# The router behind the last attention group: normalised rows made earlier, logits with the tokens stationary

**Profiler page.** The page is one execution under the profiler, slowest core; times in us unless marked ns, Lnnn a source line. Parts: engine busy times, 40 slices in busy tenths (PEclk is TensorE's granted clock), DMA queues, the critical chain, the costliest instruction groups (busy, mean ns, idle before and its releaser), DMA issues. The chain is left out here.

```text
span 1682.9 us, 23648 instructions
## 1 busy us (share of the span) xinstructions
PE 1439.8 (86%) x7010; PEld 1135.7 (67%) x7019; DVE 1042.2 (62%) x2143; ACT 774.0 (46%) x1483; POOL 569.6 (34%) x584
## 2 busy tenths in 40 slices
PE   1448686778999999999987999999999975299995
PEld 0226464556788888888865888888888863278884
DVE  6887777544566666666666666666666667863331
ACT  1435353543554545545454555545454535353432
POOL 1133334324323333332331333332334210165553
PEclk9769798989999999999999999999999997599998
DMA  4210100010000000001002000000000019136564
GB/s 175 83 42 15 49 12 0 0 60 19 25 20 19 31 12 31 19 31 41 19 13 82 20 12 31 19 31 12 19 31 12 1 30 382 56 74 121 100 111 64
DMA packets 56302, 81.08 MB, mean 48 GB/s; under 512 B 3440, under 2 KB 32624, under 8 KB 56256
## 3 DMA queue, kind: packets, MB, share of 16 engines
q1 hardware_dynamic: 47520, 60.07, 10.3%
q0 software_dynamic: 8736, 20.45, 6.7%
HBM read 61.90 MB, written 18.61 MB: 48 GB/s over the span
## 5 line engine op out<-in xcount | busy, mean ns | idle before, releaser
L665 POOL TENSOR_SCALAR probs<-probs,row_sum_inv 128x512 f32<-128x512 f32 x256 | 176.2, 695 | 462.0 <-DVE row_sum_inv L1392 462.0
L954 ACT ACTIVATE probsT_hi<-ps 128x512 fp32r<-128x512 f32 x256 | 150.7, 590 | 239.3 <-PE ps L1869 239.3
L927 ACT ACTIVATE probs<-masked_scores,neg_max 128x512 f32<-128x512 f32 x256 | 184.7, 722 | 31.0 <-DVE neg_max L1373 29.8
L1404 DVE TENSOR_TENSOR probsT_lo<-ps,probsT_hi 128x512 fp32r<-128x512 f32 x256 | 176.6, 690 | 30.5 <-ACT probsT_hi L954 27.1
L1373 DVE CUSTOM_DVE_ANT_0 masked_scores<-ps,penalty 128x512 f32<-128x512 f32 x256 | 174.9, 684 | 31.0 <-DVE x_tok L1434 14.8
L1869 PE MATMUL ps<-ident,probs 128*128 128x128 f32 x1024 | 154.0, 273 | 1.8 <-DVE probsT_lo L1404 1.0
L1869 PEld LDWEIGHTS ps<-ident,probs 128*128 128x128 f32 x1024 | 128.1, 141 | 35.6 <-POOL probs L665 1.3
L1434 DVE SCALAR_TENSOR_TENSOR x_tok<-ps,y_gate,x_tok 128x512 f32<-128x512 f32 x128 | 96.1, 751 | 63.8 <-PE ps L1710 62.0
L1420 DVE TENSOR_TENSOR oT_lo<-ps,oT_hi 128x512 fp32r<-128x512 f32 x64 | 44.3, 692 | 139.8 <-ACT oT_hi L966 139.8
L1708 PE MATMUL ps<-kT_hi,qT_hi 128*128 128x512 f32 x256 | 110.1, 430 | 6.9 <-DVE neg_max L1373 3.9
L1708 PE MATMUL ps<-xT_hi,wq_hi 128*128 128x512 f32 x256 | 111.5, 435 | 0.4 <-PE ps L1731 0.4
(11 more groups left out here) (321 smaller groups left out, 3417.8 us busy)
## 6 DMA issues: line engine op xcount, KB each, us to landing
wq_raw<-in_L_xattn_Wq SPq DMA_DIRECT2D x16, 512.0 KB, 3.2
wo_raw<-in_L_xattn_Wo SPq DMA_DIRECT2D x16, 512.0 KB, 3.2
x_tok<-in_x SPq DMA_DIRECT2D x4, 1024.0 KB, 6.9
gate_up<-in_fside_BxS2xS SPq DMA_DIRECT2D x4, 1024.0 KB, 5.1
out_y<-x_tok SPq DMA_DIRECT2D x4, 1024.0 KB, 9.1
expert_raw<-in_L_ffn_gate_w SPq DMA_DIRECT2D x8, 512.0 KB, 7.4
expert_raw<-in_L_ffn_up_w SPq DMA_DIRECT2D x8, 512.0 KB, 8.0
expert_raw<-in_L_ffn_down_w SPq DMA_DIRECT2D x8, 512.0 KB, 9.1
```

What stands on the lines that cost most here:

```text
L665: ins = G.tensor_scalar(pr[h][:, i, :], pr[h][:, i, :], rinv[h][:, i:i + 1], 1.0, ALU.mult, ALU.mult)
L927: A.activation(pr[h][:, i, :], sm[i][:, :], ACT.Exp, bias=nbias[h][:, i:i + 1], scale=-1.0, accum_out=rsum[h][:, i:i + 1]).then_inc(s_exp[ ...
L954: A.activation(pTh[:, i, :], ps[:, 2 + i % 2, :], ACT.Copy).then_inc(s_pth, 1)
L1404: V.tensor_tensor(pTl[:, i, :], ps[:, 2 + i % 2, :], F32R_AS_F32(pTh[:, i, :]), ALU.subtract).then_inc(s_ptl[i % 2], 1)
```

**Old kernel.**

- time, median of 3 runs: 1685.47 us (1683.37 to 1686.76)
- the profiled execution's own time: 1684.66 us
- its span: 1682.9 us
- TensorE busy: 1439.8 us, 86%
- VectorE busy: 1042.2 us, 62%
- ScalarE busy: 774.0 us, 46%
- GpSimd busy: 569.6 us, 34%
- mean granted TensorE clock: 0.944 of full speed
- last add of attention starts: 1382.41 us
- plan's first instruction on VectorE starts: 1432.50 us
- first transposes of gathered rows start: 1468.03 us

**Task.**

```python
x = x + tanh(g_xattn[1]) * attention(layernorm(x), ctx, mask, Wq, Wk, Wv, Wo)
h = layernorm(x)                                   # (4, 512, 512)
var = mean(h * h, axis=-1, keepdims=True)
router_in = norm_w * (h * rsqrt(var + 1e-6))
logits = router_in @ router_w.T                    # 8 experts
topw, topi = top_k(softmax(logits), 2)
topw = topw / sum(topw)
# each token through its 2 experts: (silu(h @ gate) * (h @ up)) @ down
x = x + tanh(g_ffn[1]) * sum(topw * expert_out) * 4
```

**Change tried.** Statistics of batches 0 to 2 are put into units 0 to 2 of the last attention group; one square root covers the three. The rows of batches 0, 1 and 2 are normalised in units 2 and 3, and batch 0 is turned before the last projection. The statistics of batch 3 are taken between its additions. The transposed tokens become the stationary operand of the logits (128 x 128), the moving one is the high and low router weights side by side (16 columns, then 8 with the low part of the tokens), and the results lie with tokens on partitions: the copy and the small transposes back are gone, and VectorE adds the two halves. ScalarE squares run apart from the batches, into SBUF instead of PSUM. The first two stores of normalised rows stand ahead of the expert weights, the last two behind batch 1's share of them. VectorE's wait for GpSimd's constants moves behind the router. Each split of expert 3 and later stands one place later on ScalarE.

```diff
     xns.close()
 
     pr_ = ExitStack()
-    rwh = buf(pr_, "router_hi", [P, DT, NE], FP32R)
-    rwl = buf(pr_, "router_lo", [P, DT, NE], FP32R)
+    dxn_first = buf(pr_, "d_x_normed0", [P, TT, D], FP32)
+    rwc = buf(pr_, "router_hi_lo", [P, DT, 2 * NE], FP32R)
...
                     store_x(b)
             with sp.Fori(bp, NG) as g:
                 load_group(bp * NG + g, g)
+        def store_normed(b):
+            sp.wait_ge(s_dxn, b + 1)
+            sp.dma_start(normed_rows[b * S:(b + 1) * S, :].rearrange("(n p) d -> p n d", p=P),
+                         dxn[b][:, :, :]).then_inc(s_xst, 16)
+
+        store_normed(0)
+        store_normed(1)
         sp.wait_ge(s_yadd[1], LEAD + 2 * 2 * NG * 2)
         for b in range(B):
             for e in range(2 * b, 2 * b + 2):
                              down_w[e, :, :].rearrange("(n p) f -> p n f", p=P)).then_inc(s_wraw[e], 16)
             if b < 2:
                 store_x(2 + b)
-            sp.wait_ge(s_dxn, b + 1)
-            sp.dma_start(normed_rows[b * S:(b + 1) * S, :].rearrange("(n p) d -> p n d", p=P),
-                         dxn[:, b * TT:(b + 1) * TT, :]).then_inc(s_xst, 16)
+            if b == 1:
+                store_normed(2)
+                store_normed(3)
...
             act.wait_ge(s_var, n + 1)
             A.activation(std[:, :], mv[:, :, 1], ACT.Sqrt, bias=eps_ln[:, :]).then_inc(s_std, 1)
 
+        def early_std_of():
+            act.wait_ge(s_var, LN_D + 1)
+            A.activation(early_std[:, :], early_mv[:, :, 1], ACT.Sqrt, bias=eps_ln[:, :]).then_inc(s_std, 1)
+
         def a_std_of(b):
             act.wait_ge(s_avar, b + 1)
             A.activation(a_std[:, :], a_mv[:, :, 1], ACT.Sqrt, bias=eps_ln[:, :]).then_inc(s_astd, 1)
...
+                    early_std_of()
                 more_q = not (last and u >= 2)
                 if h == 0 and more_q:
                     evict_q(n + 2, h)
...
                 group(n0 + g * 4, m0 + g * 2, False)
-            group(n0 + 4 * (NG - 1), m0 + 2 * (NG - 1), True, following=2 if bp == 0 else None)
-        def router_batch(b):
+            group(n0 + 4 * (NG - 1), m0 + 2 * (NG - 1), True, following=2 if bp == 0 else None, router=bp == 1)
+
+        def router_hi(b):
             for t in range(DT):
                 act.wait_ge(s_dxt, LEAD + b * DT + t + 1)
+                if b:
+                    act.wait_ge(s_lt, (b - 1) * DT + t + 1)
                 A.activation(dxh[:, t, :], ps[:, t, :], ACT.Copy).then_inc(s_dxh, 1)
+
+        def router_squares(b):
+            act.wait_ge(s_dxn, b + 1)
             for i in range(TT):
                 act.wait_ge(s_ssq, LEAD + b * TT + i)
-                A.activation(ps[:, 6, :], dxn[:, bass.ds(b * TT + i, 1), :].rearrange("p o d -> p (o d)"), ACT.Square,
-                             accum_out=ssq[:, bass.ds(b * TT + i, 1)]).then_inc(s_ssq, 1)
-            act.wait_ge(s_lgT, b + 1)
-            A.activation(lgT[:, :], ps[0:NE, 4, :], ACT.Copy).then_inc(s_lgTE, 1)
+                A.activation(junk[:, :], dxn[b][:, i, :], ACT.Square,
+                             accum_out=ssq[:, b * TT + i:b * TT + i + 1]).then_inc(s_ssq, 1)
 
         def expert_hi(e):
             s = NE - 1 - e
             act.wait_ge(s_wraw[e], 48)
             A.activation(w_hi[:, s, :], w_raw[s][:, :], ACT.Copy).then_inc(s_whi, 1)
 
-        ln_std(LN_D)
-        with act.Fori(0, B - 1) as b:
-            ln_std(LN_D + b + 1)
-            router_batch(b)
+        router_hi(0)
+        router_squares(0)
+        router_squares(1)
+        ln_std(LN_D + 1)
+        router_hi(1)
+        router_squares(2)
+        router_hi(2)
+        router_squares(3)
         expert_hi(0)
-        router_batch(B - 1)
+        router_hi(3)
         act.wait_ge(s_ssq, LEAD + B * TT)
         A.activation(rms[:, :], ssq[:, :], ACT.Sqrt, bias=eps_q[:, :], scale=1.0 / D).then_inc(s_rms, 1)
         act.wait_ge(s_lc, 1)
         A.activation(pe_[:, :, :], lg[:, :, :], ACT.Exp).then_inc(s_lexp, 1)
 
         act.wait_ge(s_xst, 16 * B)
-        for e in range(1, 4):
+        for e in range(1, 3):
             expert_hi(e)
 
         def hi_rows(t0, pair=0):
...
 
         act.wait_ge(s_plan, 1)
         act.wait_ge(s_hotw, 1)
-        expert_hi(4)
+        expert_hi(3)
...
         hi_rows(1)
         act.wait_ge(s_winv, 1)
-        expert_hi(5)
+        expert_hi(4)
         silu(1)
         hi_rows(2)
         hi_gated(0)
-        expert_hi(6)
+        expert_hi(5)
 
         def slot(t0, pair=0):
             silu(t0 + 1, pair)
...
         iteration(B, False, True, False)
         dve.wait_ge(s_bdone, LEAD + B)
         base = C_BASE + 12
+        rc = Chain(dve, c_dve, base)
+
+        def early_tiles(b, tiles_):
+            for j in tiles_:
+                ins = V.bn_stats(stats[:, j, :], xt[:, b * TT + j, :])
+            return ins
+
+        def early_sums(b, ins):
+            rc.link(ins)
+            for j in range(TT):
+                ins = V.bn_aggr(early_mv[:, b * TT + j, :], stats[:, j, :])
+            if b == 2:
+                ins.then_inc(s_var, 1)
+
+        def early_factors():
+            dve.wait_ge(s_std, LN_D + 1)
+            rc.link(V.reciprocal(early_rstd[:, :], early_std[:, :]))
+
+        def early_apply(b):
+            for j in range(TT):
+                n = b * TT + j
+                ins = V.tensor_scalar(dxn[b][:, j, :], xt[:, n, :], early_mv[:, n, 0:1], early_rstd[:, n:n + 1],
+                                      ALU.subtract, ALU.mult)
+            ins.then_inc(s_dxn, 1)
+
+        def router_weights():
+            dve.wait_ge(s_rwT, 1)
+            rwT = ps[:, 4, 0:DT * NE].rearrange("p (n e) -> p n e", e=NE)
+            rc.link(V.tensor_copy(rwc[:, :, 0:NE], rwT))
+            V.tensor_tensor(rwc[:, :, NE:2 * NE], rwT, F32R_AS_F32(rwc[:, :, 0:NE]), ALU.subtract).then_inc(s_rw, 1)
+
+        def router_lo(b, chunks=range(DT)):
+            for t in chunks:
+                dve.wait_ge(s_dxh, b * DT + t + 1)
+                V.tensor_tensor(dxl[:, t, :], ps[:, t, :], F32R_AS_F32(dxh[:, t, :]),
+                                ALU.subtract).then_inc(s_dxl, 1)
 
 
         def row_max(n, i, h, bl):
...
                         next_norm(nb)
                     for k in steps.get(i, ()):
                         next_lo(nb, k, NEXT_BANKS[(nb * CN + k) % 3])
+                    if router and u == 2 and i == 1:
+                        early_tiles(2, (0, 1))
+                    if router and u == 2 and i == 2:
+                        early_sums(2, early_tiles(2, (2, 3)))
                 if more_s:
                     inverse_sum(n + 1, TT - 1, 1 - h)
+                if router and u < 2:
+                    early_sums(u, early_tiles(u, range(TT)))
+                if router and u == 2:
+                    early_factors()
+                    early_apply(0)
+                if router and u == 3:
+                    early_apply(1)
                 if h == 0 and more_q:
                     lo_q(n + 2, h)
                     lo_k(m0 + u // 2 + 1, (u // 2 + 1) % 2)
                     next_lo(nb, k, NEXT_BANKS[(nb * CN + k) % 3])
                 if steps and u == 2:
                     next_stats(nb + 1)
+                if router and u == 3:
+                    router_weights()
+                    early_apply(2)
                 if h == 1:
                     m = m0 + bl
                     for j in range(TT):
                         xj = xt[:, bass.ds((bp * 2 + bl) * TT + j, 1), :].rearrange("p o d -> p (o d)")
                         V.scalar_tensor_tensor(xj, ps[:, 6 + j % 2, :], y_gate[:, bl:bl + 1], xj,
                                                ALU.mult, ALU.add).then_inc(s_yadd[j % 2], 1)
+                        if router and u == 3 and j:
+                            dve.wait_ge(s_yadd[(j - 1) % 2], LEAD + m * 2 + (j - 1) // 2 + 1)
+                            V.bn_stats(stats[:, j - 1, :], xt[:, 3 * TT + j - 1, :])
 
                     dve.wait_ge(s_yadd[1], LEAD + m * 2 + 2)
 
             n0, m0 = bp * (4 * NG), bp * (2 * NG)
             if bp:
                 penalties(1)
+                dve.wait_ge(s_din, 32)
+                V.tensor_tensor(rw[:, :], rw_raw[:, :], nw_raw[:, :], ALU.mult).then_inc(s_rws, 1)
             lo_q(n0, 0, bank=0)
             lo_k(m0, 0)
...
             with dve.Fori(0, NG - 1) as g:
                 group(bp, n0 + g * 4, m0 + g * 2, False)
-            group(bp, n0 + 4 * (NG - 1), m0 + 2 * (NG - 1), True, following=2 if bp == 0 else None)
-
-
-        ch = Chain(dve, c_dve, base)
-        dve.wait_ge(s_din, 32)
-        V.tensor_tensor(rw[:, :], rw_raw[:, :], nw_raw[:, :], ALU.mult).then_inc(s_rws, 1)
...
-        dve.wait_ge(s_iota, 1)
+            group(bp, n0 + 4 * (NG - 1), m0 + 2 * (NG - 1), True, following=2 if bp == 0 else None, router=bp == 1)
+
+        rc.link(V.bn_stats(stats[:, TT - 1, :], xt[:, B * TT - 1, :]))
+        for j in range(TT):
...
-        def router_lo(b):
```

(128 more changed lines are left out.)

**Predicted.** The prediction took a serial chain from attention to plan, mostly VectorE, as the bound: 24 to 28 us gained there, less 7 in the last group, 0.6 in the plan and 0 to 3 in the tiles, about 17 net: 1669 us (1660 to 1678).

**Effect.** About level: a run takes 0.2% less time than it did.

The changed kernel takes 1681.95 us in the median of 20 runs (1678.66 to 1684.8), the kernel before 1685.01 us beside it: a ratio of 0.998, 95% interval 0.9973 to 0.9987. That is 3 us faster, where 16 were forecast.

What follows compares the result with a forecast made beforehand.

Steps and rivals of the forecast that it cites:

- product and turn about 5 us a batch: In the router: TensorE's logits product and turn take about 5 us a batch, overlapped with VectorE's remaining work.
- a router of 22 to 26 us: From attention's last addition to the plan's first instruction: 50.1 us shrinks to 22 to 26 us, a gain of 24 to 28.
- the strongest way to the other side: Narrow products at low clock bound the router, last group grows 10 us, tiles stall: about 1690 us; slower by over 0.2%: 0.02.
- VectorE's work taken off the router: Between attention and plan: 15 of 16 statistics (10.2 us), 12 of 16 normalisations (6.5 us) and waits between batches leave.
- The cost in the last group: In the last attention group: work moved there makes attention end 7 us later.
- the four statistics between the score maxima: On VectorE in unit 2 of the last group: four statistics add 2.7 us to the chain.
- a root on ScalarE: In the last attention group: ScalarE gets a square root amid exponentials; no separate size given.
- four normalisations ahead of the low output part: On VectorE in the last group: four normalisations, 2.2 us, stand before unit 2's low output part.
- The eight further normalisations: On VectorE before the last projection and its additions: eight normalisations, 4.3 us, about half falling into idle time.
- The plan, put at 0.6 us more: In the plan after the router: extra additions cost 0.6 us.
- the expert tiles, put at 0 to 3 us more: In the first expert tiles: later expert splits may stall them by 0 to 3 us.
- An engine busy 12 of 20 us: VectorE in the last group: busy 12.0 of the last 20 us, it looks free but is in units 2 and 3's chain.

**Why the prediction was wrong.**

Forecast were 1669 us, a gain of 16 us in a range of 1660 to 1678; the change brings 3 us (ratio 0.998, 0.9973 to 0.9987). The direction was right and the size was not.

**The main cause.** The new form of the logits, tokens stationary and 16 or 8 router columns moving, makes TensorE the limit of the router: 32 narrow products a batch, each with a 128-column weight load, at a granted clock of 0.50, 0.213 us each, 6.8 us a batch. With the old form put back and the new schedule kept, the router falls from 39.3 to 29.2 us and the kernel takes 1669.4 us, ratio 0.9925 (0.9908 to 0.9941) to the kernel before. With the new form alone in the old schedule it takes 1688.4 us, ratio 1.0038 (1.002 to 1.0057). So the schedule earns 0.75%, nearly 13 us, and the form gives most of it back. With half of the narrow products left out the router is 11.5 us shorter. The half clock is a large part of it: started at full clock, the same products went every 0.111 us, which is 3.5 us a batch, against 2.8 us for the old form's twelve products of 0.23 us (both estimates from these times). It is not owed to TensorE's idle time ahead of the second turn: with that filled by wide products the clock was at 1.00 when the narrow products began and at 0.50 from 2.5 us later on.

**The step that failed: "product and turn about 5 us a batch", and from it a router of 22 to 26 us.** A product takes 6.8 us and a turn 3.3 to 3.5 us, 10.2 us a batch; three of these and one more product make about 37 of the 39.3 us (40.0 from the start of the last addition, from which the forecast counts). The 5 us had no row behind them: they held at full clock only (3.5 us for 32 products started every 0.111 us, and 1.9 us of turn), and the forecast had the turns and products overlapped with VectorE's work, where TensorE's own sum set the length. Even in the old form the new schedule's router took 29.2 us and not 22 to 26: the first turn (3.07 us) and most of the last product run at half clock, and ScalarE has an expert split of 2.75 us ahead of the last batch's high parts.

**The warning was in the page before.** TensorE's clock line shows 0.7 and 0.5 in the slices of the router and the plan, and the transposes' mean of 313 ns in the router mixes executions at either level. It could not be read off in full: the mean clock of that router was 0.79, with products of 512 columns at 1.00 in the middle of it, and with the narrow products it fell to 0.54. The weight loads of the new form could be counted, 128 of 128 columns where before 48 of 8 columns were loaded. The prediction did name the low clock as the strongest way to the other side, but gave it a small chance, and priced it together with a last group 10 us longer and a stall of the expert tiles, which did not come.

**VectorE's work taken off the router.** It is gone as forecast: statistics, normalisations and waits no longer set the router's length, and VectorE stands idle 19.4 us ahead of its low parts there. What left the path was worth what the summed rows say only as long as no other engine took the path over; TensorE did.

**The cost in the last group, put at 7 us.** It is 6.6 us: from the first transposes of unit 2 to the end of the last addition 21.4 us before and 28.0 us after. That the size is right is in part luck. Of the terms named, the chain has the four statistics between the score maxima (2.4 us), a root on ScalarE, which comes with a table load (1.28 us), and four normalisations ahead of the low output part (1.9 us). The eight further normalisations, counted at half of 4.3 us, are not on it. In their place stand three things that the forecast did not count: the turn of the router weights and of batch 0 ahead of the last projection (2.2 us), two statistics between the last additions (1.2 us), and TensorE's clock, which was 0.83 between 1360 and 1380 us where it was 1.00 before. TensorE was busy only 2.4 of the 7.3 us from 1366 us on, waiting for the new work on VectorE and ScalarE; in the 4.2 us that followed the clock was 0.52, and products of 512 columns took 0.43 us instead of 0.23. That is about 2 us, an estimate from five such products and eight transposes. All of these together are more than 6.6 us, since waits that stood in this chain before are gone. An engine busy 12 of 20 us was not free there.

**The plan, put at 0.6 us more, and the expert tiles, put at 0 to 3 us more.** The plan takes 36.3 us before and 36.2 after: the copy and the addition that came in take 0.65 us on its chain, and the reciprocal that stood at its start (0.34 us) is off it. The tiles' 219.9 us in the profiled execution, 5.8 us more, are hardly the change's: in five further kernels with the same late splits they take 213.2 to 216.0 us, before the change 214.1. This execution was the slowest of 20; its chain shows two scatters of 8.95 and 7.51 us early in the tiles (start us, us, what), where later ones take about 5:

```profile
1479.22 8.95 DMA out_y<-expert_rows,row_token
...
1489.08 7.51 DMA out_y<-expert_rows,row_token
...
1497.50 5.07 DMA out_y<-expert_rows,row_token
```

Without them, 6.6 us more in the last group, 10.0 less in the router and 0.1 less in the plan are -3.5 us, and the medians differ by -3.1 us. These are single executions, and the part ahead of unit 2 alone differs by up to 5.7 us between executions of the same work, so it is partly chance that the two come this near.

**What to carry to other kernels.**

When waits and VectorE work are taken out of a serial stretch, sum each engine that is left, TensorE with its weight loads included, and where the page shows a clock below full in that stretch, sum it at half clock too; the largest of these sums is the new floor, and here it was 37 us and not 24. Making the wide operand stationary is not cheap because the moving one is narrow: in the same schedule the router took 29.2 us with 48 products of 512 columns and 8-column weights, and 39.3 us with 128 narrow ones and 128-column weights. Judge a change of two parts part by part: its schedule was worth nearly 13 us, its form cost 9 of them.

**What the runs showed of the hardware.**

TensorE can be full and at half clock. In the router after the change its products and its weight loads are busy 33.7 and 33.6 of 34 us, and the granted clock is 0.50, 1.2 GHz. Begun at 1.00, the narrow products started every 0.111 us and fell to every 0.213 us after 2.5 us without a pause, while products of 512 columns with 8-column weights, begun at half clock, ran at 1.00 after two to four microseconds (0.43 us each, then 0.23), in the kernel before and with the old form in the new schedule. The Trainium skill, page "TensorE: Matmul & The Clock Gate", section "What's actually happening", puts the clock down to how busy the engine has been. By the busy share of the profile the trace does not agree, as the engine was full; the measurement decides.

The narrow product's pace does not follow its moving columns. At half clock the products start every 0.213 us with 16 moving columns and with 8, and the transposes, with 128 moving columns, every 0.208 us (3.33 us for 16). What these share is a load of 128 columns. A product of 512 moving columns with an 8-column load takes 0.43 us at that clock, so 128 columns by themselves would be 0.11 us (an estimate). That the load sets the pace fits all of this; no run changed the load alone. The Trainium skill, the same page, section "LDWEIGHTS (loading the stationary operand)", says that the time of a load follows the columns; by its formula 128 columns take about 107 ns, an estimate. The trace is near that at full clock (a product every 111 ns) and shows twice that, 213 ns, at half clock.

Why the clock falls was not settled: with a product of 448 columns before every fourth narrow one it fell too, only later, and in the order of the token tiles, with longer waits for the low parts, it stood above 0.50 for parts of the router.
